# Order of weight and token transfers around a mixture of experts, and of the last item of a cross-attention

## The edit

In the cross-attention's item 7, the scores of the next pair go ahead of the turn of this one, one head at a time; ScalarE's exponential then waits for the turn that reads the probabilities before, VectorE takes the row maximum ahead of the copy of the turned probabilities, and the reciprocal of the second half comes with the last pair. The output product of every item waits for each half of its input by itself. In the mixture, the second weights of expert 0 and both of expert 1 are issued ahead of the tokens; the wait for the former on ScalarE moves in the code, but not in ScalarE's order. At the mixture's end, the statistics of the second half come ahead of the normalization of the first, and the tokens go back in the latent stage.

```diff
@@ -824,6 +824,10 @@
                 return True, True, True
             return 0 <= i < B, i + 1 < B, i > 0
 
+        def last_item(i):
+
+            return isinstance(i, int) and i == B - 1
+
         with nc.Block() as block:
             @block.sync
             def _(sp):
@@ -885,6 +889,8 @@
                         pe.wait_ge(job_used[1], before(i - 1, 1) + QK // 2 + (0 if isinstance(i, int) and i <= 1 else 1))
                     for e in range(PER):
                         rows = slice(e * DH, (e + 1) * DH)
+                        if last_item(i) and u > 0:
+                            pe.wait_ge(p_ready, (i * U + u - 1) * PER + e + 1)
                         last = pe.matmul(S_BANK(u, e)[0:T, 0:S], qt[p][rows, u, :], kt[p][rows, u, :], start=True, stop=True)
                     last.then_inc(s_ready, 1)
 
@@ -937,8 +943,10 @@
                             u = a * HU + m
                             last = pe.transpose(out[:, m * T:(m + 1) * T], inv[:, u * 128:(u + 1) * 128], ident[0:T, 0:T])
                     elif kind == OUT:
-                        pe.wait_ge(ot_ready, 2 * i)
-                        last = accumulate(pe, out[0:T, 0:D], [(ot[:, m, :], core.wo[:, m, :]) for m in range(M)])
+                        for m in range(M):
+                            if m % HU == 0:
+                                pe.wait_ge(ot_ready, 2 * i - 1 + m // HU)
+                            last = pe.matmul(out[0:T, 0:D], ot[:, m, :], core.wo[:, m, :], start=(m == 0), stop=(m == M - 1))
                     else:
                         pe.wait_ge(normed_ready, i)
                         for c in range(KD):
@@ -949,8 +957,12 @@
                     heads, front, tail = parts(i)
                     for u in range(U):
                         if heads:
+                            if last_item(i) and u + 1 < U:
+                                scores(i, u + 1, p)
                             turn(i, u)
-                            if u + 1 < U:
+                            if last_item(i):
+                                pass
+                            elif u + 1 < U:
                                 scores(i, u + 1, p)
                             elif front:
                                 scores(i + 1, 0, 1 - p)
@@ -1034,9 +1046,17 @@
                 def round_(i, p):
                     heads, front, tail = parts(i)
                     for u in range(U):
-                        if tail and u == 0:
+                        if tail and u == 0 and not (isinstance(i, int) and i == B):
                             invert(i - 1, 1)
-                        if heads:
+                        if last_item(i):
+                            if u + 1 < U:
+                                row_max(i, u + 1)
+                            else:
+                                invert(i, 1)
+                            copy_turned(i, u)
+                            if u == U_RA - 1:
+                                invert(i, 0)
+                        elif heads:
                             copy_turned(i, u)
                             if u + 1 < U:
                                 row_max(i, u + 1)
@@ -1077,6 +1097,8 @@
                     for e in range(PER):
                         g = u * PER + e
                         act.wait_ge(max_ready, (i * U + u) * PER + e + 1)
+                        if last_item(i) and u > 0:
+                            act.wait_ge(pt_ready, (i * U + u - 1) * PER + e + 1)
                         act.activation(PROB(u, e)[:, :], S_BANK(u, e)[0:T, 0:S], ACT.Exp, bias=negmax[:, g:g + 1],
                                        accum_out=total[:, g:g + 1]).then_inc(p_ready, 1)
 
@@ -1622,9 +1644,6 @@
         with nc.Block() as block:
             @block.sync
             def _(sp):
-                for i, t, n, p, size in TOKEN_PIECES:
-                    sp.dma_start(y[p:p + size, n, :], core.x[t:t + size, i, :]).then_inc(x_moved, 16)
-
                 def load(e, p):
                     wait_past(sp, w_split, e - 1)
                     sp.dma_start(w1[p][:, :, :], d["L0_ffn_W1"][e].rearrange("(c p) n -> p c n", p=128)).then_inc(w_loaded[p], 16)
@@ -1632,17 +1651,14 @@
 
                 sp.dma_start(w2[0][:, :, :], d["L0_ffn_W2"][0].rearrange("(m p) n -> p m n", p=128)).then_inc(w_loaded[0], 16)
                 load(1, 1)
+                for i, t, n, p, size in TOKEN_PIECES:
+                    sp.dma_start(y[p:p + size, n, :], core.x[t:t + size, i, :]).then_inc(x_moved, 16)
                 core.load_cross_weights(sp, d, 1)
                 sp.wait_ge(w1_split, KD)
                 core.load_latent_weights(sp, d)
                 for e in range(2, E0):
                     load(e, e % 2)
                 sp.wait_ge(x_moved, 16 * len(TOKEN_PIECES))
-                for half in range(2):
-                    sp.wait_ge(normed_ready, half + 1)
-                    for i, t, n, p, size in TOKEN_PIECES:
-                        if n // 4 == half:
-                            sp.dma_start(core.x[t:t + size, i, :], y[p:p + size, n, :]).then_inc(core.x_back, 16)
 
             @block.tensor
             def _(pe):
@@ -1865,8 +1881,8 @@
                 dve.sem_inc(y_used, HI)
                 rounds(dve, round_)
                 dve.wait_ge(y_used, HI * (E0 + 1))
+                statistics(range(4, TILES))
                 normalize(0, range(4))
-                statistics(range(4, TILES))
                 normalize(1, range(4, TILES))
                 for b in (1, 3):
                     empty_tokens(dve, dve.tensor_copy, b)
@@ -1898,8 +1914,6 @@
                         act.wait_ge(core.expert_loaded, 32)
                     act.copy(w1_high[0][:, k, :], core.first_w1(k)).then_inc(w1_rounded, 1)
                 act.copy(xt_high[:, :, COLS[1]], core.xt[:, :, COLS[1]]).then_inc(xt_rounded, 1)
-                act.wait_ge(w_loaded[0], 16)
-                act.copy(w2_high[0][:, :, :], w2[0][:, :, :]).then_inc(w_rounded, 1)
 
                 def high(e, half, m):
                     c, size = 2 * FM * e + FM * half + m, (512, N - 512)[half]
@@ -1928,6 +1942,9 @@
 
                 def round_(e, p):
                     if parts(e)[0]:
+                        if first(e):
+                            act.wait_ge(w_loaded[0], 16)
+                            act.copy(w2_high[0][:, :, :], w2[0][:, :, :]).then_inc(w_rounded, 1)
                         relu(e, 0)
                         relu(e, 1)
                         if first(e):
@@ -1957,9 +1974,10 @@
                 rounds(act, round_)
                 deviation(0, range(4))
                 for n in range(TURNS_FIRST):
+                    if n == 3:
+                        deviation(1, range(4, TILES))
                     empty_turned(n)
                 empty_tokens(act, act.copy, 0)
-                deviation(1, range(4, TILES))
                 for n in range(TURNS_FIRST, len(turns)):
                     empty_turned(n)
                 empty_tokens(act, act.copy, 2)
@@ -2037,6 +2055,8 @@
 
                 @block.sync
                 def _(sp):
+                    for i, t, n, p, size in TOKEN_PIECES:
+                        sp.dma_start(core.x[t:t + size, i, :], core.tokens[p:p + size, n, :]).then_inc(core.x_back, 16)
                     for i in range(2):
                         sp.dma_start(core.x1_ctx[i][:, :, :], d["ctx_t"][i].rearrange("(c p) n -> p c n", p=128)).then_inc(core.x1_ctx_loaded[i], 16)
                     sp.wait_ge(strips_cleared, 1)
```

## The computation

```python
x = _layernorm(x + _L0_attn_ref(x, ...))             # state space
x = _layernorm(x + _L0_xattn_ref(x, ctx_768, ...))   # 16 heads of 64, 375 keys
x = _layernorm(x + _L0_ffn_ref(x, ...))              # 8 experts, top 2
x = _layernorm(x + _L1_attn_ref(x, ...))             # latent attention, causal
x = _layernorm(x + _L1_xattn_ref(x, ctx_768, ...))
x = _layernorm(x + _L1_ffn_ref(x, ...))

# _L0_xattn_ref
scores = jnp.einsum('bqhd,bkhd->bhqk', q, k) * scale
attn = jax.nn.softmax(scores, axis=-1)
out = jnp.einsum('bhqk,bkhd->bqhd', attn, v).reshape(B, Nq, h * dh)
return out @ Wo + bo

# _L0_ffn_ref (combine: the two largest gates of a token, normalized; 0 elsewhere)
h = jnp.square(jax.nn.relu(jnp.einsum('td,edh->teh', xt, W1)))
y = jnp.einsum('teh,ehd->ted', h, W2)
out = jnp.einsum('te,ted->td', combine, y)
```

## Baseline

| | before |
|---|---|
| time, median of 3 (lowest to highest) | 1054.21 us (1052.16 to 1057.5) |
| the profiled execution | 1052.41 us, span 1050.6 us |
| TensorE busy | 978.9 us, 93% |
| VectorE, ScalarE, GpSimd busy | 55%, 39%, 14% |
| turns, scores and products of a pair of heads (item 7, 458.97 to 461.65 us) | 1.13, 0.89, 0.80 us, some of it overlapped |
| granted clock, 442 to 455 and 455 to 462 us (item 7) | 0.87, 0.76 |
| granted clock, 490 to 497.5 us (mixture, expert 0) | 0.60 |
| granted clock, 661 to 675 us (first part of the latent stage) | 0.80 |

### One profiled run, no edit

The page is one execution under the profiler, slowest core; times in us unless marked ns, Lnnn a source line. Parts: engine busy times, 40 slices in busy tenths (PEclk is TensorE's granted clock), DMA queues, the critical chain, the costliest instruction groups (busy, mean ns, idle before and its releaser), DMA issues. The chain is left out here.

```text
span 1050.6 us, 17783 instructions
## 1 busy us (share of the span) xinstructions
PE 978.9 (93%) x6554; PEld 756.4 (72%) x6554; DVE 579.3 (55%) x1306; ACT 411.7 (39%) x1077; POOL 150.5 (14%) x151
## 2 busy tenths in 40 slices
PE   6899789999999999977999999898889999999985
PEld 4587677877777778657899999375567677777663
DVE  1878545555555565554855656247735444545544
ACT  2465524333343333324454544256633223323221
POOL 0243510110110100002344331210010000000000
PEclk9999899999999999987999999899999999999998
DMA  4500100000000000006521100440000000000000
GB/s 152 194 2 1 45 21 1 17 16 1 15 0 0 0 0 0 0 1 226 164 80 40 40 1 20 109 78 2 1 20 15 15 15 16 4 12 24 6 5 18
DMA packets 26542, 36.18 MB, mean 34 GB/s; under 512 B 3632, under 2 KB 22144, under 8 KB 26480
## 3 DMA queue, kind: packets, MB, share of 16 engines
q1 hardware_dynamic: 26480, 35.35, 11.4%
HBM read 30.75 MB, written 2.75 MB: 32 GB/s over the span
## 5 line engine op out<-in xcount | busy, mean ns | idle before, releaser
L1080 ACT ACTIVATE x_prob<-bank,x_negmax 112x375 f32<-112x375 f32 x128 | 72.2, 569 | 155.3 <-DVE x_negmax L996 155.3
L1805 DVE TENSOR_TENSOR moe_h_low<-moe_sq,moe_h_high 128x512 fp32r<-128x512 f32 (+1 forms) x64 | 55.4, 886 | 49.3 <-ACT moe_h_high L1907 35.5
L1882 POOL TENSOR_TENSOR moe_sq<-moe_r 128x512 f32<-128x512 f32 (+1 forms) x64 | 64.4, 1010 | 111.3 <-ACT moe_r L1916 89.6
L996 DVE TENSOR_REDUCE x_negmax<-bank 112x1 f32<-112x375 f32 x128 | 64.1, 542 | 9.1 <-PE bank L888 7.1
L101 PE MATMUL bank<-moe_w_high,moe_h_high 128*128 128x256 f32 x224 | 63.4, 283 | 0.2 <-DVE moe_shifted L1764 0.2
L101 PE MATMUL bank<-moe_w_low,moe_h_high 128*128 128x256 f32 x224 | 63.4, 283 | 0.0
L101 PE MATMUL bank<-moe_w_high,moe_h_low 128*128 128x256 f32 x224 | 63.3, 283 | 0.0
L1916 ACT ACTIVATE moe_r<-bank 128x512 f32<-128x512 f32 (+1 forms) x64 | 34.8, 545 | 72.6 <-PE bank L101 68.1
L909 PEld LDWEIGHTS bank<-x_prob_t,x_v 125*64 125x64 f32 x768 | 38.0, 139 | 34.9 <-issue 30.9
L1001 DVE COPY x_prob_t<-bank 125x336 f32<-125x336 f32 x128 | 59.0, 499 | 5.7 <-PE bank L897 3.7
L888 PE MATMUL bank<-x_kt,x_qt 64*112 64x375 f32 x256 | 58.2, 532 | 0.7 <-DVE x_kt L988 0.7
(11 more groups left out here) (368 smaller groups left out, 2265.7 us busy)
## 6 DMA issues: line engine op xcount, KB each, us to landing
moe_w<-in_L_ffn_W SPq DMA_DIRECT2D x15, 512.0 KB, 4.8
ctx_t<-in_ctx_t SPq DMA_DIRECT2D x8, 376.0 KB, 4.8
x_ctx_t<-in_ctx_t SPq DMA_DIRECT2D x8, 376.0 KB, 3.2
wk<-in_L_xattn_Wk SPq DMA_DIRECT2D x2, 1024.0 KB, 6.4
wv<-in_L_xattn_Wv SPq DMA_DIRECT2D x2, 1024.0 KB, 9.1
wq<-in_L_xattn_Wq SPq DMA_DIRECT2D x2, 1024.0 KB, 11.2
wo<-in_L_xattn_Wo SPq DMA_DIRECT2D x2, 1024.0 KB, 13.1
w_in<-in_L_attn_W_in SPq DMA_DIRECT2D x1, 1160.0 KB, 7.1
```

The source lines that it names most:

```text
L996: dve.tensor_reduce(negmax[:, g:g + 1], S_BANK(u, e)[0:T, 0:S], AX_X, ALU.max, negate=True).then_inc(max_ready, 1)
L1080: act.activation(PROB(u, e)[:, :], S_BANK(u, e)[0:T, 0:S], ACT.Exp, bias=negmax[:, g:g + 1], accum_out=total[:, g:g + 1]).then_inc(p_ready, 1)
L1805: dve.tensor_tensor(h_low[half][:, m, 0:size], sq[m % 2][:, 0:size], h_high[half][:, m, 0:size].bitcast(F32), ALU.subtract).then_inc(low_d ...
L1882: pool.tensor_tensor(sq[m % 2][:, 0:size], r[m % 2][:, 0:size], r[m % 2][:, 0:size], ALU.mult).then_inc(sq_done, 1)
```

## Forecast, written ahead of the run

The prediction took TensorE, at 93% of the span, to bound the kernel, leaving gains only where it waits or runs at a low clock. It stated its terms' sum as 16.5 us, giving 1037.5 us, range 1031 to 1045.

## Measured

Run time went down by 1.5%.

| | before | after |
|---|---|---|
| time, median of 4 (lowest to highest) | 1053.18 us (1051.48 to 1057.5) | 1039.02 us (1033.69 to 1041.08) |
| ratio (95% interval) | | 0.9846 (0.9802 to 0.9890) |
| profiled execution: span, clock | 1050.6 us, 0.978 | 1038.1 us, 0.977 |
| TensorE busy | 978.9 us, 93% | 977.9 us, 94% |

A forecast was written before the change was run, and what follows sets the result against it.

The forecast's parts named there:

- three places: Last item of the first cross-attention with its tail, 6.5 us; mixture's start, 6 us; mixture's end, 4 us and 1 us.
- the one term that did not come: Behind TensorE's 4.85 us wait at the mixture's end: 1 us back from the 0.80 clock that followed.
- first term: First cross-attention's last item and tail: 4.5 us from scores ahead of turns, 1.44 us wait gone, 0.5 us earlier reciprocal; 6.5 us.
- Scores ahead of the turns: First cross-attention's last item: each head pair, 3.30 us before, loses some 0.8 us; 4.5 us over seven pairs.
- The forecast's own limit: Head pairs of the last item: TensorE's own work, 1.13, 0.89 and 0.80 us, somewhat less overlapped, limits the gain.
- Output product by halves and the earlier reciprocal: Cross-attention's tail: first half runs while VectorE prepares the second, so 1.44 us of wait goes; earlier reciprocal gives 0.5 us.
- Weights ahead of the tokens: Mixture's start: expert 0's second weights arrive in time, ending a 3.50 us wait; about 2.5 us of clock returns; 6 us.
- Transfers back out of the mixture's end: Mixture's end: fourteen transfers back hold the stage's end while TensorE waits 4.85 us; moving them counts 4 us.
- 1 us of the clock behind TensorE's wait at the mixture's end: After the 4.85 us wait at the mixture's end: 1 us of the 0.80 clock that followed should return.
- come about as early as they are needed: Latent stage: transfers back take 8.81 us before a 3.08 us clearing; strips then arrive about when needed, nothing more counted.
- this chain: Latent stage, strongest way to end slower: latent attention waits for it by 20 us or more, 1060 us; chance of slower 0.03.

## Review

### Why the prediction was right

The forecast was 1037.5 us, and 1039.02 us were measured. Its three places and their mechanisms were right, but that the number came so near is in part luck. Its terms, 6.5, 6, 4 and 1 us, add up to 17.5 us and not to the 16.5 us that it states; the microsecond lost there is as much as the one term that did not come. Its first term, 6.5 us for the attention, was reached only with the help of the clock: the new order gives 4.9 us. And the gain was 14.2 us in four runs of each kernel, but 18.0 us beside nine other runs of the kernel before (medians of 1057.24 and 1039.21 us). What moved the traced times most beyond the terms was the clock at the kernel's end, which the forecast does not have.

The main cause of the gain is that TensorE lost idle time, and time at the lower clock with it, at three places, each in its own stage: with the cross-attention's part of the change alone the stretch from the start of its last item, item 7, to the mixture took 34.2 us instead of 40.9 us, 4.9 us of it by the order and 1.9 us by the clock; with the weights issued first, and nothing else, the mixture took 166.8 us instead of 173.7 us; with the tokens sent back in the latent stage alone, the turns and the stage's end took 8.0 us instead of 11.9 us. The three sum to 17.5 us, and the whole change measured 17.1 us between two traces whose ends ran at the same clock, 16.3 us in a second trace of the changed kernel. The three ratios multiply to 0.979; the whole measured 0.9846 and, beside more runs of the kernel before, 0.9804.

- Scores ahead of the turns, forecast 4.5 us over seven pairs of heads at some 0.8 us each: right in its mechanism, but too high. The last turn did begin 4.2 us earlier (458.03 us instead of 462.27 us), but the order makes 2.4 us of it: from the projection to the last turn it was 24.0 us, and 26.4 us in the kernel with the weights issued first and the old order, whose clock stayed at 1.00 there. The other 1.9 us are the clock, which was 0.63 and then 0.56 between 450.49 and 458.97 us in the kernel before. Where nothing else stood between, two turns were 2.78 us apart instead of 3.30 us, 0.5 us a pair. The forecast's own limit leaves about that much: turns, scores and products of 1.13, 0.89 and 0.80 us make 2.82 us.
- Output product by halves and the earlier reciprocal, forecast 2 us: right in its mechanism, 2.5 us. The product's wait of 1.44 us went, as the second half was prepared during the first.
- Weights ahead of the tokens, forecast 6 us: right, 7.0 us. The wait of 3.50 us went, and the 24 products behind it, which had run at a clock of 0.61, took 4.26 us instead of 7.18 us up to the next product, 2.92 us less. Of the half microsecond that remains, 0.3 us is a later wait that became shorter, 0.86 us instead of 1.19 us. The Trainium skill, page "TensorE: Matmul & The Clock Gate", section "HAM oscillation — how this bites in real kernels", describes a kernel whose waits for transfers let the clock fall, so that the products behind each wait start at the lower clock. The trace agrees, with 0.61 behind this wait.
- Transfers back out of the mixture's end, forecast 4 us: right, 3.9 us. It is their issue that went: it had ended at 659.61 us, and TensorE's next work began at 660.46 us. The new order of the statistics brought nothing there: from the first turn to the last copy of the tokens the engines took 7.5 us before and 7.6 us after.
- 1 us of the clock behind TensorE's wait at the mixture's end: wrong. The latent stage's first part did gain 2.5 us, at a clock of 0.98 instead of 0.87, but the products behind it took 10.0 us instead of 7.4 us, at 0.70 instead of 1.00. In two traces of each kernel both together took 31.3 to 31.5 us, so the net gain was nothing. The 7.4 us were an exception; in the second traces the first part won 0.9 us and the products lost 1.1 us. With the transfers back as the only change it was 1 us, 30.3 us together: why the changed kernel doesn't have it stays open.
- That the strips, which the latent attention reads and which are cleared and filled behind the transfers back, come about as early as they are needed: nearly. TensorE's time over the attention itself stayed the same (315.6 and 315.8 us), but the chain of transfers back, clearing and rearrangement ended the first part 0.5 us later, 2.96 us of waiting instead of 2.44 us; with SyncE waiting for the clearing later, it was 2.44 us again. The forecast left a chance that this chain makes the attention wait by 20 us or more; it cost 0.5 us. The transfers took 9.99 us of issue there, against 8.81 us in the mixture. The clearing of 3.08 us is not in the rows that the forecast gives for it, but the trace of the kernel before has it, at 663.29 us.

The 12.5 us between the first two spans are fewer than 17 us because the end of the last stage, which the change doesn't touch, took 43.3 us in the one and 48.1 us in the other. The kernel before, traced once more, took 48.1 us there too, in another execution, and the kernel with the transfers back alone 43.4 us: it does not take the change to make the end long. What was not tried is to hold the clock up at that place, so why it falls in one execution and not in the other stays open, as does which of the latent stage's two parts pays for the low clock.

### What to carry to other kernels

Issue first what the first consumer waits for, and let transfers that no engine of this stage needs be issued in the next one: fourteen small transfers were 9 us of issue, and they held TensorE for 3.5 us at the start of a stage and for 3.9 us at its end. Where the last item of a pipeline has no next item to fill its waits, its order may differ from that of the others. And before a difference of half a per cent is explained, cut both traces at the same instructions and look at the granted clock of the stretches that were not changed.

### What the hardware showed

The clock of TensorE fell or held at the same place of the same instructions, by execution. Behind the same wait of 2.58 us twelve products took 2.45 us in one trace and 4.71 us in another of the same kernel, and the end 43.3 or 48.1 us; the granted clock of that end was 0.90 and 0.76; in the changed kernel's last 14 us it was 0.50, the lower of the two levels (1.2 GHz). The changed kernel with SyncE's wait for the cleared strips moved ended in 46.2 us, between the two. The Trainium skill, page "TensorE: Matmul & The Clock Gate", section "What's actually happening", says that one and the same kernel starts with a differing number of products at the lower clock from run to run. The traces here show such a difference far behind the kernel's start: it makes 4.8 us, a third of what the change gained. In the first cross-attention's last item, the same instructions took 39.0 us in one trace and 40.9 us in another, at clocks of 1.00 and 0.92.

A clock that is won in one stretch may be paid in the next: the latent stage's first part and the products behind it took 21.4 and 10.0 us in the changed kernel, 23.9 and 7.4 us in the kernel before. With SyncE's wait for the cleared strips moved the two took 20.8 and 8.8 us, and the stretch behind them 1.6 us more, at a clock of 0.91 instead of 1.00 in its first 20 us. It is no fixed sum: with the transfers back alone the two took 21.4 and 8.9 us, and the stretch behind them no more than before.
